# Banded attention: the query operand's even and odd head groups in shared columns, four copies a block

### What does this kernel compute?

```python
x = x + L0_attn(layernorm(x))            # causal, 16 heads
x = x + L0_xattn(layernorm(x), ctx)      # a recurrence over the tokens
x = x + L0_ffn(layernorm(x))             # a linear layer in fp8 steps
# L1_attn: banded
qkv = (x @ qkv_w.T).reshape(B, N, 3, 32, 16).transpose(2, 0, 3, 1, 4)
attn = einsum('bhnd,bhmd->bhnm', q, k) * 16 ** -0.5
m = local_mask(8, N)     # (8 - |i - j| / 2) / 8 where i - 8 <= j < i + 8, else 0
attn = softmax(where(m != 0, attn * m, -inf))
out = einsum('bhnm,bhmd->bhnd', attn, v) ... @ proj_w.T + proj_b
# and then
x = x + L1_xattn(layernorm(x), ctx)      # 16 heads
x = x + L1_ffn(layernorm(x))             # 8 experts, 2 for each token
```

### What does the change do?

Groups 2j and 2j+1 now lie in the same columns of `QBD`: the column of constants repeats after four heads, so that each copy writes head h in the upper rows and head h + 4 in the lower rows. Four copies a projection take the place of eight, `QBD` is half as large, the matmul of the scores reads the same rows at the shared column block, and the memset that zeroed `QBD` ahead of the stage is gone.

```diff
-    c[:, C_ROW:C_ROW + P // DH1] = (p // DH1 == np.arange(P // DH1)[None, :]) * float(DH1) ** -0.5
+    c[:, C_ROW:C_ROW + P // DH1] = (p // DH1 % 4 == np.arange(P // DH1)[None, :]) * float(DH1) ** -0.5
...
-        QBD = area(W, 0, KT_D * 2 * NBLK, 4, BLK)
+        QBD = area(W, 0, KT_D * NBLK, 4, BLK)
...
                         last = pe.matmul(ps[:, half, b * WIDE:(b + 1) * WIDE],
-                                         QBD[r, (2 * j + half) * NBLK + b, :, :].rearrange("p h q -> p (h q)"),
+                                         QBD[r, j * NBLK + b, :, :].rearrange("p h q -> p (h q)"),
                                          bKT[r, j, BLK * b:BLK * b + WIDE], start=False, stop=b == NBLK - 1)
...
-                    for h in range(P // DH1):
-                        last = act.activation(QBD[:, (2 * n + h // 4) * NBLK:(2 * n + h // 4 + 1) * NBLK, h % 4, :],
+                    for h in range(4):
+                        last = act.activation(QBD[:, n * NBLK:(n + 1) * NBLK, h, :],
                                               o[:, 0:T].rearrange("p (b q) -> p b q", b=NBLK), ACT.Copy,
                                               scale=own_head[:, h:h + 1])
...
             pool_attention(pool, ch, causal)
-            ch.fresh()
-            pool.wait_ge(causal.x_done, NT)
-            ch.done(pool.memset(QBD, 0.0))
             stage_over(pool, 1)
```

### What did one profiled run look like?

The page is one execution under the profiler, slowest core; times in us unless marked ns, Lnnn a source line. Parts: engine busy times, 40 slices in busy tenths (PEclk is TensorE's granted clock), DMA queues, the critical chain, the costliest instruction groups (busy, mean ns, idle before and its releaser), DMA issues.

```text
span 2344.4 us, 37428 instructions
## 1 busy us (share of the span) xinstructions
PE 1980.8 (84%) x12473; PEld 1459.1 (62%) x12488; DVE 1725.4 (74%) x2675; ACT 1191.7 (51%) x2174; POOL 674.8 (29%) x890
## 2 busy tenths in 40 slices
PE   6999999843789999996588989822999999999997
PEld 4665555522357777774355666512888888888885
DVE  4688888887846666665557676531999999999995
ACT  2444444423544433443134444422788888888884
POOL 1022222125420001101211221124255536556543
PEclk9999999865999999999799999855999999999998
DMA  5000000005100000000543333074133133143110
GB/s 231 1 2 9 9 9 9 10 19 212 72 14 14 13 13 13 15 18 16 86 95 74 78 82 87 2 313 138 36 140 146 49 146 140 45 154 139 44 45 5
DMA packets 85469, 160.72 MB, mean 69 GB/s; under 512 B 39482, under 2 KB 64314, under 8 KB 81152
## 3 DMA queue, kind: packets, MB, share of 16 engines
q1 hardware_dynamic: 68448, 113.75, 15.8%
q0 software_dynamic: 11312, 35.55, 4.2%
q10 hardware_dynamic: 5616, 10.23, 1.5%
HBM read 98.51 MB, written 33.18 MB: 56 GB/s over the span
## 4 chain that ended last, share of the span: by engine, by line
PE 66%; DVE 15%; ACT 6%; issue 5%; POOL 4%; DMA 2%; SPq 1%; DVEq 0%; ACTq 0%; POOLq 0%; PEldq 0%; another core or an unknown queue 0%
PE ps L693 21%; PE ps L2437 9%; PE ps L2439 9%; PE ps L2438 9%; PE ps L1128 2%; ACT W L1239 2%; PE ps L2432 1%; POOL sorted_rows L2321 1%; PE ps L1151 1%; DVE small L547 1%; PE ps L1468 1%; PE ps L1441 1%; PE ps L727 1%; PE ps L762 1%; PE ps L1445 1%
## 5 line engine op out<-in xcount | busy, mean ns | idle before, releaser
L2551 DVE TENSOR_TENSOR ring<-W,ring 128x1024 fp32r<-128x1024 f32 x390 | 467.9, 1246 | 30.2 <-ACT ring_last L2511 18.9
L2511 ACT CAST ring<-W 128x1024 fp32r x390 | 397.5, 1052 | 124.6 <-PE ps L2439 115.9
L693 PE MATMUL ps<-scr,W 128*128 128x256 f32 (+1 forms) x1408 | 341.2, 388 | 28.7 <-ACT W L1239 12.0
L693 PEld LDWEIGHTS ps<-scr,W 128*128 128x128 f32 (+1 forms) x1408 | 252.0, 189 | 79.7 <-ACT W L1239 15.2
L693 PE MATMUL ps<-W,scr 128*128 128x512 f32 x512 | 251.3, 636 | 15.6 <-DVEq L1817 6.8
L2437 PE MATMUL ps<-ring,rows_turned 128*128 128x512 f32 x546 | 217.3, 398 | 6.4 <-DVE ring L2551 6.4
L2439 PE MATMUL ps<-ring,rows_turned 128*128 128x512 f32 x546 | 214.6, 393 | 0.0
L2438 PE MATMUL ps<-ring,rows_turned 128*128 128x512 f32 x546 | 214.4, 393 | 0.0
L2595 POOL TENSOR_SCALAR scr<-scr,cst 128x512 f32<-128x512 f32 x38 | 136.9, 3604 | 206.9 <-ACT scr L2494 206.7
L693 PEld LDWEIGHTS ps<-W,scr 128*128 128x128 f32 x512 | 99.1, 204 | 127.8 <-issue 113.1
L560 POOL TENSOR_TENSOR small<-small 128x2 f32<-128x2 f32 x120 | 30.5, 254 | 464.6 <-DVE small L553 458.2
(11 more groups left out here) (314 smaller groups left out, 4217.7 us busy)
## 6 DMA issues: line engine op xcount, KB each, us to landing
W<-in_w SPq DMA_DIRECT2D x16, 2048.0 KB, 12.3
W<-in_wo SPq DMA_DIRECT2D x8, 2048.0 KB, 17.5
sorted_rows<-scr POOLq DMA_DIRECT2D x1, 10062.0 KB, 44.4
rowb<-sorted_rows ACTq DMA_DIRECT2D x39, 256.0 KB, 2.7
query_rows<-q_high SPq DMA_DIRECT2D x64, 128.0 KB, 3.0
key_rows<-k_high SPq DMA_DIRECT2D x64, 128.0 KB, 3.3
W<-in_w_qkv SPq DMA_DIRECT2D x2, 3072.0 KB, 11.7
W<-in_ctx_t SPq DMA_DIRECT2D x8, 512.0 KB, 3.7
```

The costliest lines, as they stand in the source:

```text
L693: last = pe.matmul(o, w(k), x(k), start=(k == 0), stop=(k == KT_D - 1))
L2511: act.copy(ring[slot][:, 0, :], chunk_of_weights(off[c >= UPS], c)).then_inc(ex["chunk_high"], 1)
L2551: dve.tensor_tensor(ring[slot][:, 1, :], chunk_of_weights(off[c >= UPS], c), ring[slot][:, 0, :].bitcast(F32), ALU.subtract).then_inc(ex[" ...
```

### How fast was the old version?

| | |
|---|---|
| time, median of 3 runs | 2350.16 us (2348.15 to 2350.27) |
| the profiled execution | 2346.25 us, span 2344.4 us |
| TensorE matmul (PE) busy | 1980.8 us, 84% of the span |
| TensorE weight load (PEld) busy | 1459.1 us, 62% |
| VectorE (DVE) busy | 1725.4 us, 74% |
| ScalarE (ACT) busy | 1191.7 us, 51% |
| GpSimd (POOL) busy | 674.8 us, 29% |
| copies to `QBD` (L1239, ACT) | 256, 96.6 us busy in all, mean 491 ns of one |

### Did it help?

The kernel now needs 1.1% less time.

The changed kernel took 2324.93 us (median of 4 runs, 2321.67 to 2325.65) against 2350.22 us for the kernel before (4 runs): 25.3 us less. The ratio of the runs is 0.9885, with a 95% interval of 0.9866 to 0.9904; of the time before, that is 27 us less, between 23 and 31. The forecast was 2331 us, 19 us less. The profiled execution after took 2321.67 us.

What follows compares the result with a forecast made beforehand. The prediction took TensorE to set the banded stage's pace, with its idle time left to win. Of 21.9 us of waits for copies it took 19 us: 2350.2 - 19 = 2331 us, range 2324 to 2341 us.

Steps and rivals of the forecast that it cites:

- the wait for the release counts: Banded stage: TensorE idled 16 times, 21.9 us in all, for ScalarE's copies to release the accumulator bank it refills.
- the 48.3 us of ScalarE's work: Banded stage: halving the copies from 256 to 128 takes 48.3 us off ScalarE, which is not itself the gain.
- four copies fewer cover the mean wait: Banded stage: four copies fewer, 0.377 us each, release the bank 1.5 us sooner, against waits of 1.4 us each.
- 2.9 of the 21.9 us would be kept: Banded stage: 19 of 21.9 us gained, the rest lost to waits longer than 1.5 us and others coming forward.
- The rival named with this term: Banded stage: TensorE waits instead for VectorE's softmax part for the next group; time stays 2349 us; within 0.2%, chance 0.05.
- the removed memset gives nothing: Ahead of the banded stage: GpSimd's 6.92 us memset ended at 545.34 us, then GpSimd idled 8.59 us; no gain.
- the rest of the kernel stays as it was: Outside the waits for the copies: the sum had no term, only 19 us off 2350.2 us.
- The range, 9 to 26 us less: Whole kernel, 2324 to 2341 us: from half the waits given back to some idle time without a named releaser going too.

### Why the mechanism was right and the gain was forecast too small

The main cause: TensorE sets the pace of the banded stage, and twice a batch it idled until ScalarE had made the last of eight copies out of a PSUM bank that it wanted to refill. With four copies the bank comes free 1.46 us sooner, 13 of the 16 waits were 1.39 us, and of their 21.9 us of idle time 0.8 are left. The stage, from its first copy to its last score matmul, went from 411.4 to 389.3 us. With eight copies put back into the changed kernel the same 21.9 us of waits returned and the time was that of the kernel before within the noise, 2348.7 us against 2346.3.

- That the wait for the release counts, and not the 48.3 us of ScalarE's work: right. (The work that went was 46.5 us of copies; they are busy 96.6 us before and 50.1 after.) With four more operations placed behind the release, ScalarE was busier than before the change (22.58 of 50 us against 20 to 21), and the scores still took 373.2 us from first to last, as in the changed kernel.
- That four copies fewer cover the mean wait: right, and nearly exact. The forecast had 1.5 us sooner against 1.4 us of wait. With six copies before the release, half of the waiting came back, 11.0 us, and about half of the stage's gain went, 384.0 us against 373.2 and 393.9.
- That 2.9 of the 21.9 us would be kept, by waits longer than 1.5 us and by other waits coming forward: wrong. This is the step that failed, the term of the sum that was mis-sized: 0.8 us were kept. Only one wait was longer than 1.5 us, 2.29 us, and it kept 0.83. Nothing came forward: TensorE's idle time over the scores fell from 25.3 to 5.3 us, and its waits for VectorE were no longer than before (2.5 us ahead of the turns in both). Up to the last score the stage became 22.1 us shorter, and not 19. The rival named with this term, VectorE's softmax close behind the copies, did not occur either: with six, four or eight copies the stage follows the copies alone.
- That the removed memset gives nothing: right within what can be measured. The changed kernel took 2328.0 us without and 2329.3 us with it, and the scores took the same 373.2 us. The kernel before without its memset took 0.19% more in 12 runs; no stage of its trace is longer for it, but that trace is of the fastest of the twelve.
- That the rest of the kernel stays as it was: not quite, and this was not in the sum. The end of the stage, from the last scores to the last residual add, took 27.5 us instead of 25.1. The same eight matmuls of the output projection took 5.37 us instead of 3.67, at a mean granted clock of 0.68 instead of 1.00, and the two groups of matmuls ahead of them were slower too. So the traces show 22.1 us gained up to the last scores and 2.4 us given back, a net of 19.7 us. That this is close to the 19 us of the forecast is luck: a discount that was too large and a loss that was not in the sum nearly cancel.
- The range, 9 to 26 us less, was drawn from waits and idle time alone, with nothing for the scatter of the whole kernel, and the first measured gain, 25.3 us by the medians and 27 by the ratio, lies at its far end by the one and beyond it by the other. The kernel before took 2343 to 2356 us in 37 further runs on two chips. The later stages, which the change does not touch, took 1238 to 1248 us from one profile to the next, and 1238.2 and 1243.8 us in two profiles of the changed kernel. Four measurements of kernels with the same 373.2 us of scores gave 25.3 us less, 23.2 when the changed kernel was run again, 21.9 with the memset put back, and 18.8 with the four operations behind the release. So what the first measurement has over the net 19.7 us of the stage is not explained by the copies: in its pair of profiles it lay 1.5 us ahead of the stage and 3.3 us behind it, and in a second profile of the changed kernel the stages behind took 2.3 us more than before, not less. Whether a microsecond or two outside the stage belongs to the change stays open; no stage shows it twice.

### What carries over to other kernels?

Where one engine sets the pace, take the sum of its own waits for an instruction as the gain, and not that instruction's work on the other engine; then compare the length of each single wait with the time by which the release comes sooner. If the waits are alike and shorter than that, and no other engine is near its limit, forecast nearly all of this idle time: take off what single longer waits keep (here 0.83 us of one), and nothing for waits that the profile does not show. Draw the range by how far executions scatter, and allow for stages at the end of which the pacing engine's clock can fall.

### What did the runs show of the hardware?

The granted clock of TensorE fell at the end of the banded stage in some profiles and not in others, and the 2.4 us that this cost undid a tenth of the gain. The same eight matmuls of the output projection, in the kernel before, the changed kernel, and the changed kernel with eight copies:

```profile
1094.64 3.67 PE L693 MATMUL ps<-W 128*128 128x512 f32 x8 [0.33 <-ACT W L1234]
```

```profile
1071.74 5.37 PE L693 MATMUL ps<-W 128*128 128x512 f32 x8 [0.33 <-ACT W L1234]
```

```profile
1096.25 4.53 PE L694 MATMUL ps<-W 128*128 128x512 f32 x8
```

The stretch that ends in them, before and after (length, then busy time of PE, PEld, DVE, ACT and POOL with their instructions, granted clock, DMA share, GB/s):

```profile
1088.00:1096.00 8.00, 4.69 (x27) 3.47 (x28) 4.74 (x16) 1.58 (x3) 0.00 (x0) 1.00 0.00 0
```

```profile
1065.00:1072.00 7.00, 5.07 (x25) 4.46 (x26) 4.13 (x14) 0.99 (x2) 0.00 (x0) 0.76 0.00 0
```

Ahead of both TensorE was idle for half of the time: at the same place of the loop it was busy 2.02 of 4 us before (1084.6 to 1088.6 us) and 1.97 of 4 us after (1061 to 1065 us). Before, the clock stayed at 2.4 GHz; after, the mean of 0.76 says that it spent part of the stretch at 1.2 GHz, and the eight matmuls, at a mean of 0.68, took 5.37 / 3.67 = 1.46 times as long. So the same work on TensorE was followed by a fall in one profile and by none in the other. The kernel with eight copies put back has the waits and the scores of the kernel before and lost part of this too, 4.53 us, so the fall is not tied to the number of copies alone. All four profiles of kernels with four copies before the release show 5.37 us, and one with six copies 5.62; both profiles of kernels with separate columns, the kernel before with and without its memset, show 3.67. Whether the split is chance, the new place of the stage's end in time, or something else in the change stays open.

The Trainium skill, page "TensorE: Matmul & The Clock Gate", section "What's actually happening", has the gate pass either half or all of the pulses, by how busy the array has been. The 0.76 of the stretch fits a mean of the two. The same section of the Trainium skill has the number of slow matmuls at the start of a kernel vary from run to run of that kernel. No run here shows that at the end of this stage: the changed kernel took 5.37 us in both of its profiles, and the other durations are those of other kernels.
